# Graph transformer layer: row sums of both layer norms from a 257th weight column, squared deviations on ScalarE, output biases folded

**Trace summary.** How to read it: one execution, slowest core, us unless ns; L and a number is a source line. 1 busy time by engine, 2 the same in 40 slices (tenths; PEclk the granted TensorE clock), 3 DMA queues, 4 the chain that set the end, 5 groups by cost and what they waited for, 6 DMA issues and landing times.

```text
span 325.6 us, 4610 instructions
## 1 busy us (share of the span) xinstructions
PE 247.3 (76%) x1481; PEld 205.2 (63%) x1481; DVE 247.0 (76%) x405; ACT 127.1 (39%) x348; POOL 192.1 (59%) x155
## 2 busy tenths in 40 slices
PE   2999949305087969779696998989699927999890
PEld 1443537204086858659596896788579916988780
DVE  1778620495969899999979999999998779797221
ACT  1045333604335536556262533533234402534530
POOL 5660017878654657557574888888888888700111
PEclk9999987957569999999799999999969977999996
DMA  7999979979684665335352443446254052300000
GB/s 243 345 402 397 397 274 286 384 225 340 175 276 115 203 185 149 90 93 135 87 134 62 116 129 101 120 114 215 66 166 109 17 136 68 94 17 19 15 19 16
DMA packets 31424, 53.22 MB, mean 163 GB/s; under 512 B 6949, under 2 KB 12581, under 8 KB 31283
## 3 DMA queue, kind: packets, MB, share of 16 engines
q1 hardware_dynamic: 18096, 28.06, 26.4%
q0 software_dynamic: 10576, 20.11, 21.7%
q10 hardware_dynamic: 2726, 4.73, 3.8%
HBM read 61.49 MB, written 6.42 MB: 209 GB/s over the span
## 4 chain that ended last, share of the span: by engine, by line
DVE 32%; PE 18%; POOL 16%; issue 16%; DMA 10%; SPq 5%; POOLq 1%; ACT 0%; DVEq 0%; ACTq 0%
POOL gath L427 10%; PE psum L557 8%; DVE pv L1029 8%; DVE sc L985 8%; DVE idx L934 7%; POOL adj_ring L427 6%; PE psum L575 4%; DMA kv_table<-stage 4%; DMA adj_ring<-in_adj_dram 4%; SPq L323 3%; PE psum L565 3%; PE psum L589 2%; DMA gath<-kv_table,idx 2%; DVE prod L978 1%; DVE stats L1036 1%
## 5 line engine op out<-in xcount | busy, mean ns | idle before, releaser
L427 POOL DMA_INDIRECT gath<-kv_table,idx x112 | 150.2, 1341 | 83.0 <-issue 57.4
L589 PE MATMUL psum<-w,hid 128*128 128x256 f32 x272 | 65.7, 393 | 11.2 <-ACT hid L781 11.2
L575 PE MATMUL psum<-h_t,w 128*128 128x128 f32 x544 | 67.3, 276 | 0.9 <-ACT h_t L822 0.9
L575 PEld LDWEIGHTS psum<-h_t,w 128*128 128x128 f32 x544 | 65.1, 192 | 2.0 <-ACT h_t L822 1.1
L589 PEld LDWEIGHTS psum<-w,hid 128*128 128x128 f32 x272 | 51.4, 196 | 19.8 <-ACT hid L781 13.6
L557 PE MATMUL psum<-eye,pv 128*128 128x128 f32 x288 | 39.5, 297 | 29.5 <-DVE pv L1029 29.5
L557 PEld LDWEIGHTS psum<-eye,pv 128*128 128x128 f32 x288 | 36.0, 156 | 33.0 <-issue 18.6
L781 ACT ACTIVATE hid<-psum,b 128x128 f32<-128x128 f32 x136 | 40.1, 364 | 18.3 <-PE psum L575 18.3
L978 DVE TENSOR_TENSOR prod<-gath,q 128x2048 f32<-128x2048 f32 x16 | 36.6, 2286 | 11.9 <-DMA gath<-kv_table,idx 11.9
L751 ACT ACTIVATE squares<-adj_ring,minus_half 128x2048 f16<-128x2048 int32 x16 | 32.0, 1997 | 29.2 <-DVE stage L927 17.3
L985 DVE TENSOR_REDUCE sc<-prod 128x64 f32<-128x2048 f32 x18 | 40.6, 2256 | 0.1
(11 more groups left out here) (118 smaller groups left out, 251.7 us busy)
## 6 DMA issues: line engine op xcount, KB each, us to landing
adj_ring<-in_adj_dram SPq DMA_DIRECT2D x64, 256.0 KB, 8.2
kv_table<-stage ACTq DMA_DIRECT2D x16, 256.0 KB, 5.8
gath<-kv_table SPq DMA_DIRECT2D x16, 256.0 KB, 3.0
w<-in_w_dram SPq DMA_DIRECT2D x2, 1024.0 KB, 12.2
gath<-kv_table,idx POOLq DMA_INDIRECT x112, 3.6
out_dram<-outs SPq DMA_DIRECT2D x14, 128.0 KB, 2.9
xt<-in_x_t_dram SPq DMA_DIRECT2D x3, 512.0 KB, 9.4
wkvq<-in_w_kvq_dram SPq DMA_DIRECT2D x1, 512.0 KB, 4.9
```

Source lines behind the costliest of these rows:

```text
L427: pool.indirect_dma_start(dst, None, table, bass.IndirectOffsetOnAxis(ap=ids, axis=0), bounds_check=N - 1, oob_is_err=False).then_inc(done ...
L575: last = mm(bank[FF1_BANK + f // HALF_FB][:, bass.ts(f % HALF_FB, P)], w1[:, k, bass.ts(f, P)], h1_t[:, k], start=f % HALF_FB == 0 and k = ...
L589: last = mm(dst, hid[:, f], w2[:, f], start=False, stop=f == FB - 1, skip_group_check=True)
```

**Starting point.**

| | before |
|---|---|
| time, median of 3 | 332.86 us (330.3 to 333.27) |
| the profiled execution, its own time | 327.44 us |
| its span in the profile | 325.6 us |
| mean granted TensorE clock | 0.913 |
| TensorE matmul busy | 247.3 us, 76% |
| VectorE busy | 247.0 us, 76% |
| GpSimd busy | 192.1 us, 59% |
| ScalarE busy | 127.1 us, 39% |

**Computes.**

```python
def layer_norm(x, g, b):
    mu = mean(x, -1); var = mean(square(x - mu), -1)
    return (x - mu) * rsqrt(var + 1e-5) * g + b
mask = adj + eye(n)
q, k, v = h @ Wq.T + bq, h @ Wk.T + bk, h @ Wv.T + bv      # n x 8 heads x 32
scores = where(mask == 0, -1e9, einsum('nhd,mhd->hnm', q, k) / sqrt(32))
ctx = einsum('hnm,mhd->nhd', softmax(scores), v)
h1 = layer_norm(h + ctx @ Wo.T + bo, ln1_g, ln1_b)
h2 = layer_norm(h1 + relu(h1 @ W1.T + b1) @ W2.T + b2, ln2_g, ln2_b)
```

**Modification.** The weights `wo` and `w2` get a 257th column that holds the sum of their rows, and the residual's stationary blocks are multiplied by a column of ones, so that PSUM's column 256 holds each row's sum. ScalarE makes the negative mean from it, and the sum of squared deviations in a `Square` pass with an accumulator. VectorE's four statistics instructions per item go. The bias `bo` is added to the transposed x, `b2` to h1's shift, and `b1` is corrected by `w1` times `b2`, so that two bias matmuls per item go; the sums and corrections are made once, before the items. ScalarE's order changes: `exponent` comes before the third `relu`.

```diff
 ...
             sp.dma_start(wkvq[:, :, 2 * D:3 * D], rows[:, :, 2 * D:3 * D]).then_inc(q_weights_in, 16)
             for t in range(2, 4):
                 load_adj(t)
-            sp.dma_start(wo[:], w_o.rearrange("(k p) n -> p k n", p=P)).then_inc(wo_in, 16)
+            sp.dma_start(wo[:, :, 0:D], w_o.rearrange("(k p) n -> p k n", p=P)).then_inc(wo_in, 16)
             sp.dma_start(ln1_cols[:], ln1_columns).then_inc(wo_in, 16)
+            sp.dma_start(bias_blocks[:], bias_row[:, 3 * D:5 * D].rearrange("o (a p) -> (o a) p", p=P)).then_inc(wo_in, 16)
             sp.dma_start(b1[:], b_1).then_inc(ff_weights_in, 16)
             load_adj(4)
             sp.dma_start(w1[:], w_1.rearrange("(k p) n -> p k n", p=P)).then_inc(ff_weights_in, 16)
-            sp.dma_start(w2[:], w_2.rearrange("(k p) n -> p k n", p=P)).then_inc(ff_weights_in, 16)
+            sp.dma_start(w2[:, :, 0:D], w_2.rearrange("(k p) n -> p k n", p=P)).then_inc(ff_weights_in, 16)
             for r in range(2):
                 sp.dma_start(ln2[:, r], ln_rows[2 + r:3 + r, :].to_broadcast([P, D])).then_inc(ff_weights_in, 16)
             load_adj(5)
 ...
 
             def add_turned(dst, src):
                 for k in range(KD):
-                    mm(dst[:, bass.ts(k, P)], src[:, k], eye[:], is_transpose=True, start=False, stop=False, skip_group_check=True)
+                    mm(dst[:, bass.ts(k, P)], src[:, k], eye[:], is_transpose=True, start=k == 0, stop=False, skip_group_check=True)
+                for k in range(KD):
+                    mm(dst[:, D:D + 1], src[:, k], ones[:, 0:1], start=False, stop=False, skip_group_check=True)
 
             pe.wait_ge(kv_weights_in, 16)
             for t in range(T):
 ...
                 b = bank[t % 4][:, 0:D]
                 if t >= 4:
                     pe.wait_ge(q_done, t - 3)
+                if t == T // 2:
+                    pe.wait_ge(wo_in, 48)
+                    pe.wait_ge(kv_staged, T)
+                    tr(bank[FF2_BANK][:, 0:2 * KD], bias_blocks[:], eye[0:2 * KD, 0:2 * KD]).then_inc(biases_turned, 1)
                 bias(b, 0, True)
                 for k in range(KD):
                     last = mm(b, xt[:, t, k], wkvq[:, k, 2 * D:3 * D], start=False, stop=k == KD - 1, skip_group_check=True)
                 last.then_inc(q_product, 1)
 
             def wo_bank(p):
-                return bank[2 * (p % 2)][:, 0:D]
+                return bank[2 * (p % 2)][:, 0:D + 1]
+
+            def fold_b2():
+                for f in range(FB):
+                    for k in range(KD):
+                        last = mm(bank[FF1_BANK][:, f:f + 1], w1[:, k, bass.ts(f, P)], b2_cols[:, k:k + 1], start=k == 0, stop=k == KD - 1)
+                last.then_inc(b2_folded, 1)
 
             def residual_1(p):
                 if p >= 2:
                     pe.wait_ge(normed, p - 1)
                 t = tile_of(p)
-                bias(wo_bank(p), D, True)
+                if t == 0 or t == T // 2:
+                    pe.wait_ge(x_biased, 1 + t // (T // 2))
+                elif t is None:
+                    pe.wait_ge(long_x_biased, 1)
                 add_turned(wo_bank(p), xt[:, t] if t is not None else long_xt)
 
             def sum_slots(p):
 ...
                     last.then_inc(ff1_ready, 1)
 
             def second_layer(p):
-                dst = bank[FF2_BANK + p % 2][:, 0:D]
+                dst = bank[FF2_BANK + p % 2][:, 0:D + 1]
                 if p >= 2:
                     pe.wait_ge(half2, p - 1)
-                bias(dst, 2 * D, True)
                 add_turned(dst, h1_t)
                 for f in range(FB):
                     if f % 2 == 0:
 ...
                 pe.wait_ge(faults_ready, 1)
                 mm(bank[TURN_BANK][0:1, 0:2], ones[:, 0:1], faults[:, 0:2], start=True, stop=True).then_inc(faults_summed, 1)
 
+            pe.wait_ge(ff_weights_in, 80)
+            pe.wait_ge(bias_cols_ready, 1)
+            fold_b2()
             pe.wait_ge(q_done, T)
-            pe.wait_ge(kv_staged, T)
             for p in range(ITEMS + 1):
                 if p < ITEMS:
                     residual_1(p)
                     sum_slots(p)
                 if p >= 1:
                     if p == 1:
-                        pe.wait_ge(ff_weights_in, 80)
+                        pe.wait_ge(b1_fold_ready, 1)
+                        pe.wait_ge(w2_sums_ready, 1)
                     first_layer(p - 1, 0)
                 if p == 0:
-                    pe.wait_ge(wo_in, 32)
+                    pe.wait_ge(wo_sums_ready, 1)
                 if p < ITEMS:
                     project(p)
                 if p >= 1:
 ...
                     check((t - 3) // 2)
             for t in range(T):
                 q_copy(t)
-                if t == 3:
-                    check(EARLY - 1)
+            check(EARLY - 1)
 
             def ctx_copy(p):
                 act.wait_ge(ctx_summed, p + 1)
 ...
                 if p >= 1 and a == 0:
                     act.wait_ge(ff2_done, p)
                 for f in range(2 * a, 2 * a + 2):
-                    last = af(hid[:, f], bank[FF1_BANK + f // HALF_FB][:, bass.ts(f % HALF_FB, P)], ACT.Relu, bias=b1[:, f:f + 1])
+                    last = af(hid[:, f], bank[FF1_BANK + f // HALF_FB][:, bass.ts(f % HALF_FB, P)], ACT.Relu, bias=b1_fold[:, f:f + 1])
                 last.then_inc(relu_done, 1)
 
             def exponent(p):
 ...
             def norms_of(j):
                 return slice(0 if 1 <= j <= ITEMS else 1, 2 if j >= 3 else 1)
 
+            def row_mean(p, n, bank_of_rows, done):
+                u = (p + 1) % 2
+                af(minus_mean[:, u, n:n + 1], bank_of_rows[:, D:D + 1], ACT.Copy, scale=-1.0 / D).then_inc(done, 1)
+
+            def row_squares(p, n, bank_of_rows, done):
+                u = (p + 1) % 2
+                af(spare_squares[:, n], bank_of_rows[:, 0:D], ACT.Square, bias=minus_mean[:, u, n:n + 1],
+                   accum_out=sumsq[:, u, n:n + 1]).then_inc(done, 1)
+
+            def spread_1(p):
+                rows = bank[2 * (p % 2)]
+                act.wait_ge(wo_done, p + 1)
+                row_mean(p, 0, rows, mean1_ready)
+                act.wait_ge(mean1_ready, p + 1)
+                if p >= 1:
+                    act.wait_ge(sumsq1_ready, p)
+                row_squares(p, 0, rows, sumsq1_ready)
+
+            def spread_2(p):
+                rows = bank[FF2_BANK + p % 2]
+                act.wait_ge(ff2_done, p + 1)
+                row_mean(p, 1, rows, mean2_ready)
+                act.wait_ge(mean2_ready, p + 1)
+                if p >= 1:
+                    act.wait_ge(sumsq2_ready, p)
+                row_squares(p, 1, rows, sumsq2_ready)
+
             def guess_roots(j):
                 u, norms = j % 2, norms_of(j)
                 if j <= ITEMS:
-                    act.wait_ge(mv1_ready, j)
+                    act.wait_ge(sumsq1_ready, j)
                 if j >= 3:
-                    act.wait_ge(mv2_ready, j - 2)
+                    act.wait_ge(sumsq2_ready, j - 2)
                 if j >= 3:
                     act.wait_ge(rstd_ready, j - 2)
-                af(log_var[:, u, norms], mv[:, u, norms, 1], ACT.Ln, bias=eps[:, 0:1]).then_inc(log_ready, 1)
+                af(log_var[:, u, norms], sumsq[:, u, norms], ACT.Ln, bias=eps[:, 0:1], scale=1.0 / D).then_inc(log_ready, 1)
                 act.wait_ge(log_ready, j)
                 af(guess[:, u, norms], log_var[:, u, norms], ACT.Exp, scale=-0.5).then_inc(guess_ready, 1)
 
             def normalize(p):
                 u = (p + 1) % 2
-                act.wait_ge(mv1_ready, p + 1)
-                af(minus_mean[:, u:u + 1], mv[:, u, 0, 0:1], ACT.Copy, scale=-1.0).then_inc(mean1_negated, 1)
                 act.wait_ge(rstd_ready, p + 1)
-                act.wait_ge(mean1_negated, p + 1)
-                af(shift1[:, u:u + 1], minus_mean[:, u:u + 1], ACT.Copy, scale=rstd[:, u, 0:1]).then_inc(shift1_ready, 1)
+                af(shift1[:, u:u + 1], minus_mean[:, u, 0:1], ACT.Copy, scale=rstd[:, u, 0:1]).then_inc(shift1_ready, 1)
                 act.wait_ge(shift1_ready, p + 1)
                 if p >= 1:
                     act.wait_ge(h1_turned, p)
 ...
                     act.wait_ge(ff2_done, p)
                 for k in range(KD):
                     last = af(h1_t[:, k], bank[TURN_BANK][:, bass.ts(k, P)], ACT.Identity,
-                              bias=ln1_cols[:, KD + k:KD + k + 1], scale=ln1_cols[:, k:k + 1])
+                              bias=h1_shift[:, k:k + 1], scale=ln1_cols[:, k:k + 1])
                 last.then_inc(h1_copied, 1)
 
             def copy_places():
 ...
             def copy_long_q():
                 act.wait_ge(long_q_product, 1)
                 af(long_q[:], bank[TURN_BANK][:, 0:D], ACT.Copy).then_inc(long_q_done, 1)
+                for k in range(KD):
+                    last = af(long_xt[:, k], long_xt[:, k], ACT.Identity, bias=bo_cols[:, k:k + 1])
```

(98 more changed lines are left out.)

**Estimate beforehand.** VectorE was taken to bound the kernel from 78 to 175 us, then GpSimd to 258.83 us, with TensorE and the norm on the path in the last three items. 332.9 - 17.2 + 3.5 + 1 + 0.5 = 320.7 us, range 314 to 328.

**Outcome.** Change in run time: -5.3%.

| | before | after |
|---|---|---|
| time, median | 331.58 us (4 runs) | 311.73 us (311.28 to 312.44, 4 runs) |
| the profiled execution, its own time | 327.44 us | 311.37 us |
| its span | 325.6 us | 309.4 us |
| mean granted TensorE clock | 0.913 | 0.919 |
| TensorE / VectorE busy | 247.3 / 247.0 us | 255.9 / 233.8 us |

The ratio after to before is 0.947, 95% interval 0.941 to 0.954: 5.3% faster. Two of the four executions before were over 1.5% slower than the fastest and are left out of the ratio, which compares the other two (327.91 and 330.30 us) with the four after. Busy times alone do not tell the gain: three engines of four work more than before.

The account below looks back on a forecast made before the run.

Parts of the forecast that it names:

- The bound and the direction: VectorE sets the loop from 78 to 175 us, GpSimd is saturated to 258.83 us; that later stage only moves forward.
- The 17.2 us of VectorE time: Between 78 and 175 us: 7.3 us of statistics work, 1.7 us of gaps, 8.2 us waiting for the projection, all saved.
- The 3.5 us held back: 3 to 4 us taken off the gain for GpSimd colliding with VectorE's passes and roots waiting for ScalarE behind the projection.
- TensorE's added products: Four one-column products an item, eight more fp32 passes, cost 0.9 us an item, mostly in TensorE's slack.
- The strongest way to the other side: Added TensorE passes and the longer ScalarE way make projection, roots and transpose the loop: near 337 us; slower: 0.06.
- The last items: Last three items, TensorE and norm on the path: no gain, about 1 us longer, copy and square replacing a shorter statistic.
- The start: Before 61 us, where VectorE waits for the first gathers: weight-column sums and bias folding cost 0 to 1 us.

**Why the forecast came out as it did.**

An item is one tile of 128 nodes; there are 17, and item 14, in two halves, holds the nodes with many neighbours. VectorE's first product of an item marks its start.

**Main cause.** Up to item 8 the old kernel's pace was VectorE's, and the change took two things out of VectorE's program: four batch-norm instructions an item, and the wait in which VectorE stood ahead of the score reduction until TensorE had finished the projection. Both reached the end because GpSimd's gathers, which set the pace from item 8 to item 14, had been standing behind VectorE (21.3 us between 78 and 175 us) and simply began earlier. With four spare batch-norm instructions an item put back on VectorE, on constant data, the new kernel took 318.8 us instead of 311.7; with these and the wait it took 329.8 us, 1.001 times the old kernel (0.997 to 1.005). In the profiled spans the two parts are alike: 309.4, 317.4 and 325.5 us, so 8.0 us for the instructions and 8.1 us for the wait. By the medians they are 7.1 and 11.0 us, so how the gain splits is known only roughly; that both count is clear. (The middle kernel's first item began 1.9 us late; from item 0 to item 8 the three took 97.6, 104.3 and 112.3 us, so 6.8 and 8.0 us there.) The rest of the change, taken together, moved the time by no more than 0.5%.

**The bound and the direction: right.** The forecast said that VectorE sets the pace to 175 us, that GpSimd does behind it, and that the second stage only moves. Item 8 began 16.0 us earlier (159.08 for 175.12 us), the last gather of item 14 started 17.1 us earlier, the span ended 16.2 us earlier. It was confirmed from the other side: with one gather of seven left out of the new kernel, items 4 to 8 still took 47.2 us, and only the stage behind item 8 grew shorter, by 6.2 us.

**The 17.2 us of VectorE time: right.** 7.3 us of instructions, 1.7 us of gaps and 8.2 us of waiting, read from the groups of the old trace, forecast a shift of 17.2 us; 16.0 us of it came by item 8. That most of the wait would vanish and not come back at the next dependence was also tested alone: with only the first norm's statistic moved behind the scores, the old kernel took 323.2 us against 329.2, and the wait fell from 8.2 to 2.8 us. The wait was uneven: 6.0 of the 8.2 us stood ahead of two statistics, at 79.6 and 96.8 us.

**The 3.5 us held back: the step that was mis-sized.** The forecast took them off for collisions of GpSimd with VectorE and for the longer way over ScalarE. Of the 17.2 us only 1.2 were missing at item 8, and 1.0 came back by item 14, so 0.2 us was what this term measured there. The way over ScalarE is longer: 0.76 us from the start of the copy that makes the mean to the end of the squares' accumulator read, as the order of ScalarE's instructions shows, then the relus, then the guess.

```profile
139.54 0.16 ACT L827 ACTIVATE minus_mean<-psum 128x1 f32<-128x1 f32 x1
139.74 0.47 ACT L831 ACTIVATE spare_squares<-psum,minus_mean 128x256 bf16<-128x256 f32 x1
140.11 0.19 ACT L831 ACTIVATION_READ_ACCUMULATOR spare_squares<-psum,minus_mean 128x1 f32 x1
140.20 1.13 ACT L813 ACTIVATE hid<-psum,b_fold 128x128 f32<-128x128 f32 x4
141.20 0.32 ACT L860 ACTIVATE log_var<-sumsq,eps 128x2 f32<-128x2 f32 x1
141.54 0.20 ACT L862 ACTIVATE guess<-log_var 128x2 f32<-128x2 f32 x1
```

But the guess was done at 141.74 us and VectorE, which still had a 2.3 us index search to do, took it at 143.35 us. A longer way with slack behind it costs nothing: VectorE's waits for ScalarE came to 0.7 us between 78 and 160 us. The collisions did come. The 50 gathers from 78 us on took 69.5 us instead of 59.3 (1389 ns each for 1185), but they lengthened GpSimd's work inside the time in which it had waited for VectorE, so the 10.2 us were paid from its 21.3 us of waits and not from the gain. Behind item 8, where GpSimd sets the pace and collisions would have counted, the gathers took no longer than before: over all 112 the growth is only 4.5 us (1341 to 1381 ns each), less than the first 10.2. The forecast charged collisions to the path.

**TensorE's added products: right up to item 14, with less room than said.** The forecast priced the four one-column products an item at 0.9 us, mostly in slack. TensorE is busy 11.4 us of each 11.8 us item in the new kernel, so the slack that was left is 0.4 us. With the one-column products made three times an item took 13.0 us, TensorE had no gap, and the kernel took 325.5 us. The strongest way to the other side, TensorE as the loop, was about two such products (four passes, 0.42 us) away. The forecast put its time near 337 us, but its own terms, 0.9 us for each of 17 items less 7 us, give about 341. What a product costs is seen in the run with three times as many: twelve passes in 1.26 us, 0.105 us each, although each streams a single column. The Trainium skill, in "TensorE: Matmul & The Clock Gate", section "LDWEIGHTS (loading the stationary operand)", says that the load of a stationary operand lasts its number of columns divided by 1.2, in ns, which is 107 ns for 128 columns. The twelve passes agree with it at 105 ns each; the four passes that stand together in the new kernel took 0.34 us, 85 ns each.

**The last items: the right number for the wrong reason.** From the second half of item 14 to the end it took 64.3 us instead of 63.4, 0.8 us more for a forecast of 1. The forecast had TensorE and the norm on the path there, as they are, but its reason for the 1 us was that a copy and a square replace a shorter statistic. At the very end that cost nothing, from the start of the statistic or of the copy to the roots (first two lines before, last two after):

```profile
316.90 0.44 DVE stats L1046
...
318.25 0.17 DVE newton L1067
```

```profile
300.64 0.18 ACT minus_mean L827
...
302.00 0.17 DVE newton L1127
```

It is 1.35 us before and 1.36 after. What grew is TensorE's program. Of the 0.8 us, 0.35 lie in the last item's feed-forward part, which took 8.02 us (292.62 to 300.64) instead of 7.67 (309.23 to 316.90): one-column products of 0.34 us, and 0.13 us more for 257 columns than for 256, less a bias matmul of 0.11. That the forecast of 1 us came true is luck.

**The start: right.** Item 0 began 0.2 us later for a forecast of 0.5 (variants of the new kernel began it another 0.0 to 1.9 us later).

**The number.** 320.7 us was 12.2 us, or 3.7%, under the 332.86 us known then. The measured ratio of 0.947 gives about 315 us on that base, inside the range of 314 to 328; the median of 311.7 us itself lies 2.3 us under the range. The kernel before varies more between runs (327.9 to 333.3 us) than the one after (311.3 to 312.4), and its profiled execution, from which the terms were read, took 327.44 us, 5.4 us less than the base. The profiled executions differ by 16.1 us, so the terms were 3.9 us short, 3.3 of them in the 3.5 us held back.

**What to carry to other kernels.**

On the engine that sets the pace, count the idle time ahead of an instruction together with its own time: the statistics' wait for the projection was worth about as much as the instructions themselves, and moving the first norm's statistic behind independent work alone made the kernel 2.2% faster. When the engine that sets the pace gets faster, look at what the next one had been waiting: collisions and longer side ways are paid out of such slack first, and are not charged to the path while it lasts. Then read how near the others are; here TensorE was 0.4 us an item from the new pace, which one more one-column product in each norm (four passes, 0.34 to 0.42 us) would have used up.

**What the runs showed of the hardware.**

Two things of the chip showed up more sharply than expected. An fp32 pass with one moving column and new weights of 128 columns took 0.105 us in a row of twelve (0.085 in a row of four), nearly what a pass with 128 moving columns takes (24 in 2.68 us, 0.112 each), while one with 257 takes 0.224 (16 in 3.58 us). So a row sum on TensorE is cheap where it is a 257th column: the 16 passes of the second feed-forward layer took 3.60 us instead of 3.47 in the last item. For the residual it needs loads of its own, four passes for 256 features, 0.34 us.

The other is how a gather of GpSimd stretches beside VectorE's passes of two SBUF inputs. The order of GpSimd's instructions in the kernel after, around VectorE's `pv` (132.87 to 135.16 us) and `prod` (135.47 to 137.76 us):

```profile
132.35 0.99 POOL L443 DMA_INDIRECT gath<-kv_table,idx  x1 [0.31 <-issue]
133.65 2.39 POOL L443 DMA_INDIRECT gath<-kv_table,idx  x1 [0.30 <-issue]
136.34 2.29 POOL L443 DMA_INDIRECT gath<-kv_table,idx  x1 [0.30 <-issue]
138.93 1.00 POOL L443 DMA_INDIRECT gath<-kv_table,idx  x1 [0.30 <-issue]
```

A gather takes 1.00 us, and here 2.3 to 2.4 us when it starts during one of these passes; both of the long ones end 0.9 us after their pass. The one at 132.35 us, begun before `pv`, was not stretched. The Trainium skill, in "GPSIMD Engine Reference", section "8. Key points", says that GpSimd shares its SBUF interfaces with VectorE and contends with VectorE's instructions in a 2-port mode or with two SBUF inputs. The trace agrees: the gather at 138.93 us, beside VectorE's reduction of the products (one SBUF input, 138.07 to 140.35 us), took 1.00 us. Two stretched gathers and five of 1.00 us, with 0.30 us before each, make 2.69 + 2.59 + 5 x 1.30 = 11.8 us, just the length of the new item: GpSimd has no wait left there either, but with one gather of seven left out these items kept their length, so VectorE sets it.
